# Three PSUM banks for the scores and two for the maxima of the global attention, in place of two and three

## The diff under test

The maxima rotate through two banks (1, 2) and the scores through three (3, 4, 5). A score tile waits for the exponential of the tile three earlier, where it waited for that two earlier; a max tile waits for the reduction two earlier, where it waited for that three earlier. The bank of a score tile now goes by its number over the whole run. The planner reads both counts, so the fixed orders of the engines are drawn up anew. In the last tail the second half used banks 3 and 0; it now uses 0 and 7, the tail's own, and therefore waits for the "ranks" step of the image before. The matmuls that keep TensorE going at the end write to bank 3 instead of bank 7 and wait for the last exponential.

```diff
-MAX_BANKS = 3
+MAX_BANKS = 2
+SCORE_BANKS = 3
...
-END_BANKS = [(1, 2), (3, 0)]
+END_BANKS = [(1, 2), (0, 7)]
+KEEP_BANK = 3
...
-TAIL_PS, MAX_PS, SCORE_PS = ("tail", 1), ("max", 3), ("score", 2)
+TAIL_PS, MAX_PS, SCORE_PS = ("tail", 1), ("max", MAX_BANKS), ("score", SCORE_BANKS)
...
-    add("o_channels", 1, ps=ps, before=[(a, ("local_out", NT // 2 - 1)), (a - 1, ("logits",))])
+    add("o_channels", 1, ps=ps, before=[(a, ("local_out", NT // 2 - 1)), (a - 1, ("ranks",))])
...
-        score_ps = bank[4:6]
+        score_ps = bank[3:3 + SCORE_BANKS]
...
             def score_tile(b, quad, n):
                 u = b * 2 * TILES + quad * TILES + n
-                if not (isinstance(b, int) and b == 0 and quad == 0 and n < 2):
-                    after(pe, exp_made, u - 1)
-                if isinstance(b, int) and b == 0 and quad == 0 and n < 2:
-                    after(pe, head_free[1 + n], EARLY_ON[1 + n])
+                after(pe, exp_made, u - SCORE_BANKS + 1)
+                if u in (1, 2):
+                    after(pe, head_free[u], EARLY_ON[u])
...
-                mm(score_ps[n % 2][:, :], key_slot(b, quad)[0:KM, h, j * P:(j + 1) * P],
+                mm(score_ps[u % SCORE_BANKS][:, :], key_slot(b, quad)[0:KM, h, j * P:(j + 1) * P],
...
                 elif END_BANKS[h][n] == 0:
                     head_done(pe, B - 1, ("local_qkv", NT - 1))
+                elif END_BANKS[h][n] == 7:
+                    pe.wait_ge(tail_free, TAIL_COUNT)
...
             def end_keep_on(b, count):
-                pe.wait_ge(tail_free, TAIL_COUNT)
+                pe.wait_ge(exp_made, B * 2 * TILES)
                 for _ in range(count):
-                    mm(tail_ps[:, :], identb[:, :], identb[:, None, :].to_broadcast([P, HT, P]), start=True, stop=True)
+                    mm(bank[KEEP_BANK][:, :], identb[:, :], identb[:, None, :].to_broadcast([P, HT, P]), start=True, stop=True)
...
-                nc.scalar.activation(prob[:, g % 2, h, :], score_ps[n % 2][:, :], ACT.Exp).then_inc(exp_made, 1)
+                nc.scalar.activation(prob[:, g % 2, h, :], score_ps[(b * 2 * TILES + quad * TILES + n) % SCORE_BANKS][:, :], ACT.Exp).then_inc(exp_made, 1)
```

## The computation

```python
x = x + conv_attention(x)                     # softmax(q k^T) v over 1024 x 1024, q and k 16 wide
t = to_tokens(x)
a = layer_norm(t)
g = global_mha(a)                             # 8 heads of 16: softmax(q k^T / 4) v over 1024 x 1024
l = local_mha(a)                              # 4 heads of 32, window of 5 tokens
u = layer_norm(a + silu([g, l] @ fus_w1.T + fus_b1) @ fus_w2.T + fus_b2)
t = t + layer_norm(u + silu(u @ ffn_w1.T + ffn_b1) @ ffn_w2.T + ffn_b2)
t = t + top1_moe(layer_norm(t))               # 8 experts, 128 -> 512 -> 128, capacity 1280 of 8192 tokens
x = from_tokens(t)
```

## The kernel as it stood

| | |
|---|---|
| time, median of 3 runs | 1822.47 us (1820.79 to 1824.58) |
| the profiled execution | 1824.19 us, span 1822.5 us |
| busy: TensorE, weight loads | 1602.1 us (88%), 761.3 us (42%) |
| busy: VectorE, ScalarE, GpSimd | 1351.6 us (74%), 1016.2 us (56%), 674.2 us (37%) |
| mean granted TensorE clock | 0.925 |
| chain that ended last, by engine | TensorE 41%, VectorE 22%, GpSimd 11%, DMA 7% |

### One profiled run, no edit

One profiled execution on the slowest core, in us unless ns is written; L12 is line 12 of the kernel. 1 busy time (PEld: TensorE's weight loads), 2 busy tenths in 40 slices (PEclk: granted clock), 3 DMA queues, 4 the chain that ended last, 5 costly groups with the idle time before them and its releaser, 6 DMA issues.

```text
span 1822.5 us, 24879 instructions
## 1 busy us (share of the span) xinstructions
PE 1602.1 (88%) x8400; PEld 761.3 (42%) x8400; DVE 1351.6 (74%) x2782; ACT 1016.2 (56%) x1939; POOL 674.2 (37%) x1027
## 2 busy tenths in 40 slices
PE   5667899999999998989999989989998988889983
PEld 2423333443454344424543444334433323457762
DVE  3168898789878986899699869987888952626670
ACT  1321566666856674667576757665765666225332
POOL 4112301104531353145314531443355353318882
PEclk7766899999999998999999999999999987999995
DMA  4271242153316221432143214321352011024437
GB/s 128 96 183 67 88 117 71 34 138 80 100 45 174 68 76 45 132 110 76 45 133 110 76 45 130 102 76 53 105 145 85 32 42 34 23 78 81 92 38 196
DMA packets 131732, 161.70 MB, mean 89 GB/s; under 512 B 18780, under 2 KB 98401, under 8 KB 131606
## 3 DMA queue, kind: packets, MB, share of 16 engines
q1 hardware_dynamic: 115734, 148.61, 27.5%
q0 software_dynamic: 13568, 7.31, 3.0%
q10 hardware_dynamic: 2304, 4.20, 0.6%
HBM read 103.36 MB, written 58.52 MB: 89 GB/s over the span
## 4 chain that ended last, share of the span: by engine, by line
PE 41%; DVE 22%; POOL 11%; DMA 7%; issue 6%; ACT 6%; SPq 4%; another core or an unknown queue 1%; POOLq 0%; ACTq 0%; DVEq 0%
DVE gmax L2078 8%; PE bank L1483 8%; PE bank L1452 7%; POOL t_d L1317 7%; PE bank L1471 6%; PE bank L1407 6%; PE bank L1327 3%; DVE cmax L2016 3%; ACT prob L1834 2%; DMA gparts_d<-parts 2%; DMA kv_d<-lqkv 2%; PE bank L1520 2%; PE bank L1399 2%; DVE ls L2112 2%; PE bank L1510 1%
## 5 line engine op out<-in xcount | busy, mean ns | idle before, releaser
L1834 ACT ACTIVATE prob<-bank 128x512 f32<-128x512 f32 x1024 | 577.9, 596 | 337.8 <-PE bank L1471 310.4
L2078 DVE TENSOR_REDUCE gmax<-bank 128x1 f32<-128x512 f32 x1024 | 660.0, 682 | 41.1 <-PE bank L1452 35.2
L1452 PE MATMUL bank<-k_stack,q_stack 96*128 96x512 bf16 x1024 | 400.7, 401 | 50.9 <-DVE gmax L2078 36.1
L1471 PE MATMUL bank<-q_stack,k_stack 99*128 99x512 bf16 x1024 | 392.9, 394 | 34.2 <-ACT prob L1834 27.9
L1483 PE MATMUL bank<-prob,v_tok 128*32 128x512 f32 x2048 | 281.6, 624 | 0.0
L1239 POOL TENSOR_TENSOR lprod<-ql_tok,kv_win 128x640 f32<-128x640 f32 x64 | 98.9, 1566 | 420.3 <-DMA ql_tok<-ql_d 409.1
L1452 PEld LDWEIGHTS bank<-k_stack,q_stack 96*128 96x128 bf16 x1024 | 101.5, 99 | 308.4 <-DVE gmax L2078 208.6
L1471 PEld LDWEIGHTS bank<-q_stack,k_stack 99*128 99x128 bf16 x1024 | 100.6, 99 | 204.3 <-ACT prob L1834 127.6
L1317 POOL DMA_INDIRECT t_d<-kv_win,token_e x80 | 129.2, 1615 | 52.8 <-DVE kv_win L2419 28.7
L1246 POOL TENSOR_TENSOR lprod<-ls,kv_win 128x640 f32<-128x640 f32 x64 | 82.3, 1306 | 162.4 <-DVE ls L2133 162.0
L1407 PE MATMUL bank<-cv_tok,cprob 128*128 128x129 f32 x960 | 127.3, 288 | 8.3 <-DVE t_tok L2045 6.4
(11 more groups left out here) (276 smaller groups left out, 2474.8 us busy)
## 6 DMA issues: line engine op xcount, KB each, us to landing
kv_win<-kv_d SPq DMA_DIRECT2D x32, 1280.0 KB
kv_d<-lqkv SPq DMA_DIRECT2D x64, 128.0 KB, 2.0
gparts_d<-cprob SPq DMA_DIRECT2D x24, 256.0 KB
gparts_d<-parts SPq DMA_DIRECT2D x24, 256.0 KB
q_stack<-gparts_d SPq DMA_DIRECT2D x32, 192.0 KB, 3.0
k_stack<-gparts_d SPq DMA_DIRECT2D x16, 384.0 KB, 5.2
rows_d<-rows SPq DMA_DIRECT2D x10, 528.0 KB
cprob<-rows_d SPq DMA_DIRECT2D x8, 660.0 KB, 4.6
```

Source lines behind the costliest of these rows:

```text
L1452: mm(max_ps[max_bank(n)][:, :], q_stack[quad][0:KROWS, h, i * P:(i + 1) * P], key_slot(b, quad)[0:KROWS, h, j * HN:(j + 1) * HN], start=Tr ...
L1471: mm(score_ps[n % 2][:, :], key_slot(b, quad)[0:KM, h, j * P:(j + 1) * P], q_stack[quad][0:KM, h, half * HN:(half + 1) * HN], start=True, ...
L1834: nc.scalar.activation(prob[:, g % 2, h, :], score_ps[n % 2][:, :], ACT.Exp).then_inc(exp_made, 1)
L2078: v.tensor_reduce(gmax[:, h, i, j:j + 1], max_ps[max_bank(n)][:, :], AX.X, ALU.max)\
```

## A guess before measuring

The prediction took TensorE as the first limit and VectorE as the second. Its sum was 1822.5 - 20 + 43 - 8 = 1837.5 us; it predicted 1837 us, range 1797 to 1868.

## Measured

Change in run time: +1.8%.

The changed kernel takes 1853.48 us (median, 1848.34 to 1857.16) beside 1819.52 us of the kernel before: ratio 1.0185, interval 1.0164 to 1.0207, or 34 us more.

The account below looks back on a forecast made before the run.

Parts of the forecast that it names:

- A third bank for the scores: TensorE's score matmuls: one exponential (596 ns) more of slack takes away 20 of 27.9 us of waits for exponentials.
- Two banks for the maxima add 43 us: TensorE's max tiles: a tenth of 268 tiles stall 0.68 us (18 us), 63 old stalls grow 0.4 us each (25 us).
- The planner gives 8 us back: Engine orders: the planner knows both bank counts and puts other work into the gaps, taking back 8 us.
- The way to a faster kernel that was named: Planner's order spreads max tiles, reduction waits stay 36.1 us, exponential waits nearly vanish: about 1798 us; chance of faster 0.34.
- TensorE is the first limit, VectorE the second: Middle of the run, 200 us from 750 us: TensorE busy for 186.16 us, VectorE 170.16, ScalarE 128.55.
- The last tail's banks cost nothing: Last tail: its other bank was priced at nothing.

## Afterwards

### Why the prediction got the side right and not the reason

**The outcome: 34 us slower (1.85%).** The main cause is that the maxima have two banks instead of three: the planner draws orders for them in which TensorE reaches the next max tile late, and the two engines wait more for each other. VectorE stands idle for 72.5 us before its row maxima instead of 35.2, and TensorE waits for VectorE for 108.2 us in all instead of 78.9. The scores' third bank is not the cause: with two banks for each the kernel was slower still, 1863.63 us, 2.6% over the kernel before.

The size is less sure than the side. A small change of one constant makes the planner draw another order from the same steps. By the mean of three such draws on each side the banks account for about 24 of the 34 us, with an interval from nothing to some 48 us; near the middle of TensorE's matmuls the orders for two banks were some 14 us behind in all three pairs, with a scatter of 2 us within each kind. The other 10 us are within what one draw differs from another, and they have no cause shown. A part of the loss comes with a lower granted clock of TensorE, which the runs do not separate from the waits: its mean was 0.923 over ten executions of the changed kernel and 0.934 over ten executions of the kernel with three and two banks and the new last tail. Among executions of one kernel, in six sets of 7 to 13, 0.001 less came with 0.4 to 1.2 us more, so by this estimate some 4 to 13 of the 34 us go with the clock.

**What the prediction said, step by step.**

- *A third bank for the scores takes 20 us of TensorE's 27.9 us of stalls before score tiles.* The stalls fell by 17.8 us, to 10.1. The size was right. The worth was smaller than the stalls: with one fixed order for two and two banks, a third score bank took 15.5 us of stalls away, 8.9 us of it came back at the max tiles, and the kernel went from 1863.63 to 1858.68 us, with intervals that overlap.
- *Two banks for the maxima add 43 us of TensorE stalls before max tiles.* They added 10.2 us (36.1 to 46.3): 21 stalls more, where 27 were expected, but none longer (84 of 0.55 us in the mean, 63 of 0.57 before), where each of the old ones was to grow by 0.4 us and each new one to last 0.68. This is the step that failed. It priced the loss at the bank of the max tiles alone; more of it lay where VectorE waits for a late tile and where TensorE then waits for what VectorE makes behind the maxima (18.9 us more, below). The kernel that kept the order planned for two and two banks and had a third bank for the maxima on the chip shows that a bank does not repair this: TensorE's stalls before max tiles fell from 60.1 to 17.7 us, VectorE's idle time stayed at 70.4 us (75.2 with two), and the time moved from 1863.63 to 1857.0 us only. It does not show that these stalls are free, since its waits for ScalarE rose by 30 us in their place (41.6 to 71.5).
- *The planner gives 8 us back by filling the gaps.* The sign looks to be the opposite. The planner avoids stalls on paper by placing other work between the max tiles, and in such orders VectorE runs dry. So stalls at a bank looked small and the run was longer. The way to a faster kernel that was named, an order in which two banks suffice, did not come about.
- *TensorE is the first limit, VectorE the second.* By busy time, yes (186.16 and 170.16 us of 200 in the middle). But 256 small copies on VectorE, one behind every fourth reduction, with three banks and the order unchanged, added 59 us to its busy time and some 44 us to the run, so VectorE has little room. It does not follow that its idle time costs as much. At that price of 0.75 the 37 us more of idle time before the maxima would be 28 us, near the loss; but some 18 of the 37 us came off other idle time of VectorE, and in one pair of redrawn orders VectorE was idle there for 85.1 us with two banks and for 46.7 with three, and the two kernels took the same time (1.2% over the kernel before, both). The idle time is a sign of the late tiles and not a measure of their cost. The Trainium skill, page "Perfetto Trace Analysis", section "Identifying the Most-Contended Engine", warns that the busy share of matmuls misjudges how near TensorE is to its limit, because they are pipelined; the trace agrees, with matmuls of 0.38 us that start every 0.22 us.
- *The last tail's banks cost nothing.* Right: alone they gave 1816.94 us, ratio 0.9995.

The forecast of 1837 us was half of the way, and its side was in part luck: with the 10.2 us that were measured in place of the 43, the same sum gives less than the 1822.5 us of the kernel before. A term for stalls at the bank that was too large stood in for the waits behind the late tiles that were missing.

**Why two banks starve VectorE.** Over the 1024 max tiles of the trace, a matmul starts 0.06 us at the earliest after the reduction that frees its bank, and the reduction of a tile starts 0.42 us at the earliest after its matmul. That is 0.48 us from a free bank to a tile ready for VectorE. A reduction lasts 0.68 us. With two banks, VectorE works on the other bank for these 0.68 us, so TensorE may be 0.20 us late, less than one score matmul's 0.22; with three banks it may be 0.88 us late. A product with the probabilities alone holds TensorE for 1.07 us. In the changed kernel 151 reductions found VectorE idle for over 60 ns, against 78 before, and right before the matmuls of all but 16 of them TensorE was at work on something else and not waiting. That a block of other work is what makes them late is read from the order and such cases; no run changed the blocks alone. The same engine then waits for what VectorE owes it: for the guards of both attentions, the hidden layer and the guard rows, TensorE stood 29.3 us in place of 10.4.

The Trainium skill, page "Perfetto Trace Analysis", section "Optimization Strategy", reads the same gap repeating on the engine that should be saturated as a possible want of PSUM for the next tile. The trace agrees in that the idle time before the maxima grew (72.5 us with two banks, 35.2 with three), with one limit that the runs show: handing the bank back under the order planned without it left it at 70.4 us.

**How the loss stands in the plan.** The planner's own end of the run can be computed from its assumed durations. Two of its constants redraw the order: the head start of the maxima (by how many us their steps are put ahead of others when it chooses, 5 in both kernels), and the tie width (steps that could start within so many us count as ready together, 0.05 in both). For 24 draws for each count of banks (eight head starts from 3 to 8 us, tie widths of 0.03, 0.05 and 0.08) it gives:

```
maxima, scores   median end   lowest   highest (us, by the planner's durations)
3, 2             1554.2       1546.2   1563.3
2, 2             1584.1       1576.1   1595.6
2, 3             1586.2       1578.7   1598.7
```

Two banks for the maxima end 30 us later by the median, the latest draw with three lies 13 us before the earliest with two, and the scores' third bank gives nothing back. That agrees in side and size with the 24 us by the mean of three draws on each side on the chip. It does not rank draws of one kind: with three banks for the maxima the head starts of 4, 5 and 6 end at 1552, 1562 and 1557 us on paper and took ratios of 1.0022, 0.9995 and 1.0119 on the chip.

### What to carry to other kernels

Count the banks of a rotation from the consumer's side: the time from a freed bank to a ready tile, plus the longest block of other work in the producer's order, has to fit into the reductions of the other banks; here 0.48 + 1.07 us are 0.87 too long for one reduction of 0.68 and 0.18 too long for two, and 151 and 78 reductions found VectorE idle. The rule is worked out from these durations and was not tested by itself. Look at the idle time of the consumer as well as at the stalls of the producer, and take it as a sign and not as a price. Where orders are fixed when the kernel is built, look for the cost in the order: a bank added afterwards removed 42 us of stalls at the max tiles, brought others elsewhere, and took 0.4% off the time. Before an effect of 1 to 2% is put down to a change that redraws such an order, draw the order several times on both sides, since a redraw alone was worth 1.2% here, and compare the draws also at a point before the end, where they scattered less.

### What the runs showed of the hardware that was not expected

TensorE and VectorE, busy for 93% and 85% of the middle, were not one bottleneck and one with room: 59 us more of busy time on the second cost some 44 us. Semaphores and start-up are a large part of a rotation: 0.06 us from the end of a reduction to the matmul and 0.42 us from the matmul's start to the next reduction, together 0.48 us beside a reduction of 0.68. Small copies on VectorE can last as long as what GpSimd is at: of 256 copies of 128 x 64 f32 from SBUF to SBUF 205 took at most 0.28 us (median of all 0.19), while the other 51 took 0.30 to 2.34 us, and each of these ended 0.02 to 0.06 us after the end of a GpSimd instruction. So the median times the count, 48 us, missed their total of 85.3 us.
